# One tick sequence for both layers of a two-layer graph network, the second layer's rows from tick 22 on

### What is the reference?

```python
h = x @ W_enc.T + b_enc
for l in range(2):
    m = relu(concat(h[row], h[col]) @ Wm1[l].T + bm1[l])      # one message an edge
    m = m @ Wm2[l].T + bm2[l]
    agg = segment_sum(m, col)                                  # over the edges into a node
    upd = concat(h, agg) @ Wu[l].T + bu[l]
    h = layer_norm(h + upd, gamma[l], beta[l])
y = layer_norm(x + h @ W_out.T + b_out)
```

### Which lines change?

Units, one-hots, rows, chunks and updates are numbered through both layers, and every engine has one loop over 670 ticks. The second layer's dense units follow at tick 325, beside the last update of the first layer. Its rows are put at 347, 348, 350, 351, ... (tick 22 + 1.5 r of the layer) until their old places (about one in 1.8 ticks) are later, and end at the old place. The table `a_win` is reloaded in 7 pieces (now of 8 windows) from tick 309 to tick 342, each after the last chunk's units have read it and its part of the new table is stored. The first `b_win` windows are loaded at tick 343. The last update of each layer may begin 2 ticks after its last unit instead of 4 (in layer one it is at tick 328, in layer two at 652 of 650). Waits that name slots are renumbered. The picks in two PSUM banks and the sums by pairs of rows are in both kernels. Left out of the diff are lines that only lose one level of indentation or take the running number in place of layer and index.

```diff
+ROWS_AFTER = 22
+ROW_TICKS = 1.5
+SLACK = 96
...
+LAST_POST_AT = 2
...
-        self.tau = []
-        for r in range(self.rows):
-            due = int(self.tick_of(r * ROW * nodes / edges)) - AHEAD
-            self.tau.append(max(0, due, self.tau[-1] + 1 if self.tau else 0))
-        self.row_at = {t: r for r, t in enumerate(self.tau)}
-        self.pair_at = {self.tau[r]: r for r in range(self.rows) if r % 2 or r == self.rows - 1}
-        self.end = max(self.ticks + POST_AT + POST_STEPS[0], self.tau[-1] + ADD_LAG + 1)
-        self.floor = [CHUNK * sum(self.post_tick(c) < self.tau[min(r | 1, self.rows - 1)] + ADD_LAG for c in range(self.chunks))
-                      for r in range(self.rows)]
+        self.last = LAYERS * self.ticks
+        self.tau, self.post_pst = [], []
+        for layer in range(LAYERS):
+            for r in range(self.rows):
+                due = layer * self.ticks + int(self.tick_of(r * ROW * nodes / edges)) - AHEAD
+                held = layer * self.ticks + int(ROWS_AFTER + r * ROW_TICKS) if layer else 0
+                self.tau.append(max(held, due, self.tau[-1] + 1 if self.tau else 0))
+        for layer in range(LAYERS):
+            for c in range(self.chunks):
+                at = layer * self.ticks + (c + 1) * self.units + (POST_AT if c + 1 < self.chunks else LAST_POST_AT)
+                into = [r for r in range(self.rows) if r * ROW * nodes / edges < (c + 1) * CHUNK + SLACK]
+                if layer:
+                    at = max(at, self.added_at(self.rows + into[-1]) + 1)
+                self.post_pst.append(max(at, self.post_pst[-1] + POST_STEPS[layer and c > 0] if self.post_pst else 0))
+        self.row_at = {t: n for n, t in enumerate(self.tau)}
+        self.pair_at = {t: n for n, t in enumerate(self.tau) if n == self.pair_end(n)}
+        self.end = max(self.post_pst[-1] + POST_STEPS[1], self.tau[-1] + ADD_LAG + 1)
+        done = [sum(self.post_pst[n // self.rows * self.chunks + c] < self.added_at(n) for c in range(self.chunks))
+                for n in range(LAYERS * self.rows)]
+        self.floor = [CHUNK * max(done[r::self.rows]) for r in range(self.rows)]
...
-        since = tick - self.units - POST_AT
-        c = min(since // self.units, self.chunks - 1)
-        step = since - c * self.units
-        return (c, step) if since >= 0 and step < POST_STEPS[0] else None
+        for n, at in enumerate(self.post_pst):
+            if at <= tick < at + POST_STEPS[n // self.chunks]:
+                return (*divmod(n, self.chunks), tick - at)
+        return None
...
-        A_PIECE = 7
+        A_PIECE = 8
...
+                def load_a(layer, k):
+
+                    to = slice(k * A_PIECE, min((k + 1) * A_PIECE, S))
                     if layer:
+                        sp.wait_ge(dense_ready, U - P.units + (to.stop - 1) // 2 + 1)
+                        for q in range(2):
+                            sp.wait_ge(parts_stored[q], TABLE_STORES * stored_by(NS + (to.stop - 1) // 2 + 1, q))
+                    sp.dma_start(a_win[:, to, :, :].bitcast(fp32).rearrange("p s t f -> p s (t f)"), ap_dram[layer][:, to, :]
+                                 ).then_inc(a_in[k], 16)
+
+                lead = ROW_SLOTS - 2
+                for g in range(min(TB_SLOTS, NG)):
+                    load_tb(g)
+                load_bt(0)
+                load_lrel(0)
+                load_lrel(1)
+                tables_kept(0)
+                for k in range(len(a_in)):
+                    load_a(0, k)
+                h_kept(0)
+                sp.wait_ge(cleared, 1)
+                for n in range(min(lead, R)):
+                    load_b(n)
+                for u in range(P.end):
+                    g = group_at(u)
+                    if g is not None and g + TB_SLOTS < LAYERS * NG:
+                        load_tb(g + TB_SLOTS)
+                    coming = P.chunk_at(u, 6)
+                    if coming:
+                        load_bt(coming)
                     for k in range(len(a_in)):
+                        if u == U + max(k * A_PIECE // 2 - 16, ROWS_AFTER - 5 if k == len(a_in) - 1 else -P.units):
+                            load_a(1, k)
+                    if u == U + ROWS_AFTER - 4:
+                        tables_kept(1)
+                        h_kept(1)
+                        for n in range(R, R + min(lead, R)):
+                            load_b(n)
+                    if u in P.row_at:
+                        n = P.row_at[u]
+                        layer, r = divmod(n, R)
+                        k = layer * NB + r // BATCH + 2
+                        if r % BATCH == 0 and k < LAYERS * NB:
+                            load_lrel(k)
+                        if r + lead < R:
+                            load_b(n + lead)
+                    beside = P.post_of(u + 4)
+                    if beside and beside[2] == 0:
+                        load_h(*beside[0:2])
+                        if beside[0]:
+                            load_x(beside[1])
...
-                    for u in range(P.end):
-                        if u < U:
-                            dense(u)
-                        if u in P.row_at:
-                            pick(P.row_at[u])
-                        if u - SUM_LAG in P.pair_at:
-                            sum_up(P.pair_at[u - SUM_LAG])
-                        beside = P.post_of(u)
-                        if beside:
-                            post(layer, *beside)
+                for u in range(P.end):
+                    if u < P.last:
+                        dense(u)
+                    if u in P.row_at:
+                        pick(P.row_at[u])
+                    if u - SUM_LAG in P.pair_at:
+                        sum_up(P.pair_at[u - SUM_LAG])
+                    beside = P.post_of(u)
+                    if beside:
+                        post(*beside)
```

More of the change, by code:

```diff
@@ L81, in __init__, with pair_end, added_at @@
         self.late = late_tables(self.chunks, self.steps)
+    def pair_end(self, n):
+        layer, r = divmod(n, self.rows)
+        return layer * self.rows + min(r | 1, self.rows - 1)
+    def added_at(self, n):
+        return self.tau[self.pair_end(n)] + ADD_LAG
     def width(self, c):
@@ L88, in tick_of, with batch_of @@
         return c * self.units + (pos - c * CHUNK) * self.units / self.width(c)
-    def post_tick(self, c):
-        return (c + 1) * self.units + POST_AT
     def post_of(self, tick):
-        since = tick - self.units - POST_AT
-        c = min(since // self.units, self.chunks - 1)
-        step = since - c * self.units
-        return (c, step) if since >= 0 and step < POST_STEPS[0] else None
+        for n, at in enumerate(self.post_pst):
+            if at <= tick < at + POST_STEPS[n // self.chunks]:
+                return (*divmod(n, self.chunks), tick - at)
+        return None
+    def batch_of(self, k):
+        layer, q = divmod(k, self.batches)
+        return layer, q, layer * self.rows + q * BATCH, min(BATCH, self.rows - q * BATCH)
     def by_pe(self, u):
@@ L116, in order_of, with batch_tick, chunk_at @@
         return before, change
-    def batch_tick(self, q, lead):
-        return max(-1, self.tau[q * BATCH] - lead)
+    def batch_tick(self, k, lead):
+        return max(-1, self.tau[self.batch_of(k)[2]] - lead)
+    def chunk_at(self, u, j):
+        n = u // self.units + 1
+        return n if u % self.units == min(j, self.units - 1) and n < LAYERS * self.chunks else None
 def build(nc, d, nodes, edges):
@@ L373, in stored_by, with group_of, unit_of, last_unit @@
             return (n - q + 1) // 2
-        def group_of(gg):
-            c, k = divmod(gg, P.groups)
+        def group_of(g):
+            c, k = divmod(g % NG, P.groups)
             return c, k * GROUP_S, min(GROUP_S, S - k * GROUP_S)
[L380 to L391, removed]
+        def unit_of(uu):
+            n, j = divmod(uu, P.units)
+            return n, j, min(2, S - 2 * j), P.width(n % NC)
+        def last_unit(g):
+            n, k = divmod(g, P.groups)
+            return n * P.units + min(2 * k + 1, P.units - 1)
+        def group_at(uu):
+            n, j = divmod(uu, P.units)
+            return n * P.groups + j // 2 if uu < P.last and j % 2 == 0 else None
         def unit_cols(buf, n, w):
             return buf[:, 0:n * w].rearrange("p (n w) -> p n w", w=w)
-        def units_before(n):
-            return n // NC * U + n % NC * P.units
+        def slot_free(k):
+            _, _, first, n = P.batch_of(k - 2)
+            return first + n
         block = ctx.enter_context(nc.Block())
@@ L464, in dense_layers @@
             def dense_layers():
[L465 to L501, removed]
-                    if layer:
[L504 to L511, removed]
-                    for k in range(len(a_in)):
[L513 to L520, removed]
-                    for u in range(P.end):
[L522 to L526, removed]
-                        if u in P.row_at:
```

(195 more changed lines are left out.)

227 lines of the change are left out of this document (33 added, 194 removed).

### What does the profiler show before the change?

How to read it: one execution, slowest core, us unless ns; L and a number is a source line. 1 busy time by engine, 2 the same in 40 slices (tenths; PEclk the granted TensorE clock), 3 DMA queues, 4 the chain that set the end, 5 groups by cost and what they waited for, 6 DMA issues and landing times.

```text
span 2464.0 us, 34402 instructions
## 1 busy us (share of the span) xinstructions
PE 1977.0 (80%) x11206; PEld 1459.1 (59%) x11206; DVE 2125.5 (86%) x2983; ACT 1553.1 (63%) x1538; POOL 1229.8 (50%) x1094
## 2 busy tenths in 40 slices
PE   5839888738888888888888883888888888888887
PEld 3418778726666656566565662665665556665665
DVE  9998899947988998888988871899899998999995
ACT  2310000017888787878878772787788787887773
POOL 2000000027766676667766602777676666777640
PEclk7555555557898898989989885899899998999887
DMA  5411000045666565666655646555555555656541
GB/s 170 137 63 33 26 32 16 1 172 177 179 193 189 176 181 168 187 187 183 182 157 176 180 91 216 167 178 179 168 177 170 159 173 167 179 170 171 166 119 38
DMA packets 209242, 360.51 MB, mean 146 GB/s; under 512 B 83101, under 2 KB 134561, under 8 KB 209057
## 3 DMA queue, kind: packets, MB, share of 16 engines
q1 hardware_dynamic: 128538, 241.89, 31.7%
q0 software_dynamic: 34560, 70.85, 11.8%
q10 hardware_dynamic: 45960, 45.49, 5.4%
HBM read 311.84 MB, written 46.25 MB: 145 GB/s over the span
## 4 chain that ended last, share of the span: by engine, by line
PE 35%; DVE 33%; issue 15%; ACT 11%; ACTq 3%; DMA 2%; DVEq 1%; SPq 1%; POOL 0%; POOLq 0%
PE ps L851 11%; DVE t_sum L1419 6%; DVE d_acc L1443 5%; ACT oh L1091 5%; PE ps L881 5%; DVE d_acc L1430 3%; ACT oh L1093 3%; PE ps L740 3%; DVE same L1194 2%; DVE same L1195 2%; PE ps L854 2%; PE ps L855 2%; PE ps L732 2%; DVE pre L1459 2%; DMA b_win<-b_table 2%
## 5 line engine op out<-in xcount | busy, mean ns | idle before, releaser
L599 POOL DMA_INDIRECT rows<-a_table,src_ix x1080 | 1216.8, 1127 | 1149.5 <-issue 879.9
L851 PE MATMUL ps<-oh,a_win 128*128 128x508 f32 (+1 forms) x2548 | 858.7, 450 | 264.0 <-DVE t_sum L1419 91.6
L851 PEld LDWEIGHTS ps<-oh,a_win 128*128 128x128 f32 x2548 | 480.1, 210 | 471.2 <-issue 158.8
L1091 ACT ACTIVATE oh<-tb,part 128x2032 fp32r<-128x2032 bf16 (+3 forms) x338 | 609.3, 1803 | 112.9 <-issue 38.1
L1093 ACT ACTIVATE oh<-oh,part 128x2032 fp32r<-128x2032 f32 (+3 forms) x338 | 612.9, 1813 | 11.0
L1419 DVE TENSOR_TENSOR t_sum<-ps,bt_c 128x1016 f32<-128x1016 f32 (+3 forms) x442 | 494.8, 1125 | 64.2 <-PE ps L851 63.8
L1443 DVE SCALAR_TENSOR_TENSOR d_acc<-t_sum,d_acc 128x1016 f32<-128x1016 f32 (+2 forms) x416 | 468.8, 1127 | 10.4 <-DVE d_acc L1430 0.5
L881 PEld LDWEIGHTS ps<-oh_e,pre 128*128 128x128 f32 x2160 | 291.1, 209 | 12.7 <-issue 3.5
L881 PE MATMUL ps<-oh_e,pre 128*128 128x42 f32 x2160 | 288.6, 295 | 2.5 <-DVE acc L1472 2.5
L1112 ACT ACTIVATE pre<-pre 128x384 f32<-128x384 f32 x360 | 183.7, 514 | 152.4 <-DVE pre L1459 135.8
L1430 DVE SCALAR_TENSOR_TENSOR d_acc<-ps,d_acc 128x1016 f32<-128x1016 f32 (+1 forms) x208 | 240.1, 1154 | 45.2 <-PE ps L855 38.5
(11 more groups left out here) (169 smaller groups left out, 1884.6 us busy)
## 6 DMA issues: line engine op xcount, KB each, us to landing
tb<-t_dram SPq DMA_DIRECT2D x288, 508.0 KB
lrel_w<-lrel_dram SPq DMA_DIRECT2D x90, 384.0 KB
rows<-a_table,src_ix POOLq DMA_INDIRECT x1080
ap_dram<-a_parts ACTq DMA_DIRECT2D x50, 256.0 KB
a_win<-ap_dram SPq DMA_DIRECT2D x14, 896.0 KB, 16.8
b_win<-b_table SPq DMA_DIRECT2D x360, 31.5 KB
b_table<-b_parts ACTq DMA_DIRECT2D x100, 84.0 KB
a_table<-a_full ACTq DMA_DIRECT2D x50, 128.0 KB, 1.9
```

Source lines behind the costliest of these rows:

```text
L599: pool.indirect_dma_start(out=rows[:, n % ROW_SLOTS, t * FEAT:(t + 1) * FEAT], out_offset=None, in_=a_table[layer][:, :], in_offset=bass.I ...
L851: last = mm(out, a_win[:, s, t, :], oh[:, gg % OH_SLOTS, at:at + w], start=(t == 0), stop=(t == A_PARTS - 1 and not mixed))
L1091: go(made, tb[:, g % TB_SLOTS, 0:n * w], ACT.Abs, bias=part[:, 4:5]).then_inc(apart_ready, 1)
```

### What were the times without the change?

| what | before |
|---|---|
| median of 3 runs | 2468.24 us |
| profiled execution, time / span | 2465.81 / 2464.0 us |
| DVE (VectorE) busy | 2125.5 us (86%) |
| PE busy | 1977.0 us (80%) |
| ACT (ScalarE) busy | 1553.1 us (63%) |
| POOL (GpSimd) busy | 1229.8 us (50%) |
| granted TensorE clock, mean | 0.807 |

### Faster or slower?

Run time went down by 1.2%.

The kernel after takes 2438.64 us, median of 12 runs (2431.91 to 2455.54), for 2468.22 us before (12 runs, 2460.27 to 2480.34): a ratio of 0.9884, 95% interval 0.9858 to 0.9909, or 29.6 us less, between 22.5 and 35.0 us by the interval (2468.22 x 0.0091 and x 0.0142).

What follows compares the result with a forecast made beforehand. The prediction took VectorE to pace the layer body (busy 0.86, PE 0.84) and the hand-over to hold the gain: 45 - 5 + 2.5 = about 43 us, and 2468 - 43 = 2425 us, between 2409 and 2443.

Steps and rivals of the forecast that it cites:

- The main cause: At the hand-over between layers: dense units beside the last update and an earlier table reload remove idle time, 45 us.
- Gain of the hand-over less the idle share of the body: Between the layers: idle time removed, less what the body leaves idle anyway, taken as 45 us.
- bounds 36 and 51: Hand-over gain limits: PE's account at its 0.84 share leaves 36 us, VectorE's at 0.86 at most 51 us.
- SyncE's wait: At the hand-over: SyncE waits in order for the last table piece, delaying one-hot loads behind it; costs about 5 us.
- The last update two ticks sooner: End of the second layer: the last update begun two ticks sooner gives 2 to 3 us, summed as 2.5.
- Denser rows: Second layer after tick 22: rows one in 1.5 ticks for 1.8 stay under GpSimd's pace, no cost in the sum.
- the rival forecast: Second layer: bunched rows make GpSimd the bound for 150 ticks, table reload starves loads; near 2480 us, slower given 0.03.
- The other half of that rival: At the hand-over: the table reload, on top of the short last block's loads, starves one-hot loads; no separate size.

Runs made afterwards that it cites:

- the light one-hots: The kernel after with both one-hot passes of the second layer's first 11 groups over half their columns; 2433.15 us, ratio to before 0.9854.
- the even rows: The kernel after with the second layer's rows one in 1.615 ticks from tick 22 to the layer's end; 2451.04 us, ratio to before 0.9888.

### Why was the prediction right, and where its sum was off?

The forecast was 2425 us, between 2409 and 2443; the kernel took 2438.6 us. The direction and the range held; of the 43 us forecast, 29.6 us came, 22.5 to 35.0 us by the interval.

**The main cause** is the one forecast. Before, no dense unit of the second layer ran beside the first layer's last update, and the reload of the dense table and the first rows' windows came after it: from the last dense unit of layer one to the 25th of layer two it took 128.8 us, with VectorE idle for 59.5 of them. After, the same stretch takes 74.9 us with 22.3 us idle. A second kernel of the old order, with the dense table loaded in pieces of 8 windows as in the new one, gave 130.0 us and 60.7 us idle, so the size of the pieces is not the cause. Over the whole execution VectorE is idle 36.7 us less and busy 2.8 us more, which is the 33.9 us between the two profiled spans. PE ran the same 11206 matmuls in 1977.0 us before and 1975.8 us after, so the granted clock over the whole execution (0.807 and 0.809) is not where the gain comes from. Of the parts of the change that act here, one was measured alone: with the first pieces of the dense table reloaded from the layer's first tick on, and not before it, the hand-over took 79.8 us. The dense units beside the update and the rows held back were not taken apart.

**Gain of the hand-over less the idle share of the body, forecast at 45 us (bounds 36 and 51).** This term was a little too large. With the stall of the next paragraph all but taken away, VectorE is idle 17.5 us in the hand-over, so the gain before that stall is 59.5 - 17.5 = 42 us. At a pace of 0.86, VectorE's 52.6 us of work there would leave it idle for 8.6 us, and the gain would be 59.5 - 8.6 = 51 us, the upper bound of the forecast. The step that missed is that VectorE would keep that pace; how much it would fall short was a choice between two bounds. In the ticks without rows ScalarE sets the pace: each group of two ticks needs two passes of about 2.0 us over 2032 columns, table stores are issued between them, and 20 such ticks took 49.5 us with VectorE busy 41.4 us. With half of the columns made, they took 43.0 us, with VectorE busy 41.2 us. The Trainium skill, page "ScalarE: Activation LUTs", section "What ACT_TABLE_LOAD costs", gives an activation with a pointer bias as about 280 ns + 0.833 ns a column; by that, as an estimate, 1.97 us a pass. The trace agrees, at 1.99 us.

**SyncE's wait, forecast at 5 us.** Right in mechanism. The size was right as well, but the forecast worked its 5 us out from no row, so the closeness is luck. SyncE waited 18.0 us for the last table store with the one-hot loads behind it, ScalarE then waited 9.0 us for one of them. With the waits four to five ticks later in SyncE's program the last five ticks of the hand-over took 14.5 us for 20.0 us, and VectorE's idle time in the hand-over fell by 4.8 us.

**The last update two ticks sooner, forecast at 2.5 us.** This step failed: it gave nothing. From the last dense unit to the end it takes 21.1 us before, 21.7 us after, and 22.0 us with the old ticks put back. The two ticks saved were empty and cost no time; behind the last unit the time is that of the updates' own steps. With the rows spread evenly, five steps of the second-to-last update stood behind the last dense unit instead of one, and the end took 27.0 us. The prediction priced a tick by its number.

**Denser rows, forecast to cost nothing.** No cost was found. The 18 rows put off brought VectorE 18.4 us more work behind the hand-over and 16.7 us less in it, which only moves it. Behind the hand-over, up to the last dense unit, VectorE was idle 66.0 and 73.5 us in the two kernels of the old order and 58.9 to 74.0 us in the six of the new one. With the rows spread evenly over the layer the kernel was no faster (0.9888 of the time before, for 0.9884; ticks 350 to 649 in 845.3 us for 840.6 us). GpSimd, the bound of the rival forecast, was not the bound, although the rows stay bunched for 211 ticks and not for the 150 of that forecast: from tick 350 to 500 of the kernel after it was busy 340.1 of 436.2 us, and VectorE 414.0 us. The other half of that rival, a reload that starves the one-hot loads, did not come either: in the kernel after ScalarE waited for one-hot loads at the hand-over 10.4 us, of which 2.3 us stayed with SyncE's wait put later, and the reload put off to the layer's first tick made the hand-over longer by 4.9 us, not shorter.

**The sum, corrected:** 42 - 4.8 + 0 = 37 us, less 2.8 us for VectorE's longer busy time, is 34 us, the difference of the profiled spans. That the two agree so closely is in part luck: outside the hand-over VectorE was idle 6.9 us more in the first layer (145.9 us for 139.0 us) and 7.1 us less behind the hand-over (58.9 us for 66.0 us), and both are within scatter. The medians differ by 29.6 us and not by 34 us because the profiled execution of the kernel after was the fastest of its twelve; 34 us lies inside the interval of 22.5 to 35.0 us. Whether the new program costs a few microseconds in the first layer stays open: it took 942.4 to 959.0 us in six traces of the new order and 942.5 and 946.1 us in two of the old one. The last 25 dense ticks and the end took 65.6 us for 62.1 us; there PE was busy 51.8 us for 46.9 us over the same 219 matmuls, at a mean granted clock of 0.66 for 0.72. Why the clock was lower there is not shown.

### What carries over to other kernels?

Read a hole between two phases as the idle time of the engine that paces the body, on both sides of it, and not by how much shorter the hand-over gets: here 53.9 us less length was 37.2 us less idle time, and the rest was work put off. Then ask who paces the stretch once the usual work is thinned out, since another engine may be just behind (ScalarE here). In a program that issues loads in order, place a wait for late data as late as its own use allows: unrelated loads stand behind it, and here moving it by four to five ticks took 4.7 us off the hand-over.

### What did the runs show that was not expected?

- An empty tick behind the last unit is free: with the last update two ticks later the end took 22.0 us for 21.7 us. Steps of an update are not: five of the second-to-last one behind the last unit, for one, made it 27.0 us.
- The first layer, one program but for where its last ticks reload the table, took from 942.4 to 959.0 us in six traces with VectorE's work equal to about 1 us (804.0 to 805.4 us). Between the fastest (the light one-hots) and the slowest (the even rows) PE's busy time grew by as much as the stretch, over the same 3831 matmuls, and the mean granted clock fell from 0.89 to 0.87:

```profile
542.93:1485.35 942.42, 787.97 (x3831) 575.36 (x3831) 804.76 (x1101) 748.97 (x730) 593.40 (x528) 0.89 0.62 182
543.02:1501.99 958.97, 806.21 (x3831) 588.18 (x3831) 805.36 (x1102) 749.09 (x729) 597.99 (x528) 0.87 0.61 179
```

  The link is not strict: another trace took 945.3 us with PE busy 800.2 us. So the body does not seem to be paced by VectorE alone, although it is the busiest engine there. The hand-over took 74.8 to 75.4 us in three of these traces, so short stretches settle what totals can't.
- The ticks right behind the last unit run at a low granted clock, 0.59 as the mean of 2408 to 2430 us in the kernel after, with PE busy 10.5 of 22 us.
